# A decoder layer on 8 cores: the first loads and tile turns reordered, the last residual add moved to VectorE, late tiles' steps re-slotted

### Which function is being tuned?

```python
x = x + attn(layernorm(x))          # differential causal attention, 16 maps in 8 heads, rotary, rms norm
x = x + xattn(layernorm(x), ctx)    # scores = Q ctx.T / sqrt(512), softmax, times ctx
#       X = ln(Q + V_att); ffn = relu(X W1.T + b1) W2.T + b2; ln(ffn + X)
x = x + ffn(layernorm(x))           # int8: rows and columns scaled to 127, rounded, multiplied, scaled back
```

### Which lines change?

Five parts. The load of x tiles 2 and 3 is issued ahead of the rope table. ScalarE copies tile 0's turned rows (`hi_tile(0)`) and normalises tile 1 before it converts the first half of the weights, and VectorE follows in that order. For tile 7 VectorE adds x2, behind its own scaling of the product, where GpSimd added it. The step table, the lags of the late steps and the first context slot are changed. The semaphores of the hidden layer exist once for each buffer set, so that tiles may finish it in another order.

```diff
-CONTEXT_AT = (7, 10, 14, 18, 22, 28, 30, 36)
+CONTEXT_AT = (6, 10, 14, 18, 22, 28, 30, 36)
 # ON, PROJ, Q, SCORE, PROB, CROSS, XA, UP, HID, DOWN, Q8, INT8
 WHEN = [
-    (38, 40, 43, 46, 48, 51, 55, 57, 60, 63, 67, 72),
-    (47, 49, 52, 56, 57, 61, 63, 65, 68, 71, 75, 77),
-    (56, 59, 61, 64, 66, 70, 73, 75, 77, 82, 92, 94),
-    (62, 67, 70, 74, 76, 80, 82, 84, 86, 89, 99, 100),
-    (100, 102, 104, 105, 106, 108, 111, 113, 116, 121, 126, 127),
-    (101, 103, 105, 106, 107, 109, 112, 114, 117, 121, 126, 128),
-    (102, 104, 106, 107, 108, 110, 113, 116, 119, 122, 129, 142),
-    (103, 105, 107, 108, 109, 111, 114, 118, 120, 122, 134, 142),
+    (38, 40, 43, 46, 48, 51, 55, 57, 62, 63, 68, 72),
+    (46, 48, 52, 56, 57, 61, 63, 65, 68, 71, 76, 78),
+    (56, 59, 61, 64, 66, 70, 73, 75, 77, 82, 88, 90),
+    (58, 67, 70, 74, 76, 80, 82, 84, 86, 88, 96, 99),
+    (100, 102, 104, 105, 106, 107, 110, 113, 119, 121, 126, 127),
+    (101, 103, 105, 106, 107, 109, 112, 114, 120, 121, 127, 131),
+    (102, 104, 106, 107, 108, 110, 113, 115, 120, 122, 127, 131),
+    (103, 104, 106, 107, 109, 111, 114, 115, 121, 122, 137, 143),
 ]
-NORM_LAG, TOP_LAG, ROUND_LAG, CLIP_LAG = 4, 4, 5, 5
+NORM_LAG, TOP_LAG, ROUND_LAG, CLIP_LAG = 4, 5, 5, 6
+BY_VECTOR = (7,)
 ...
             load_matrix(2)
+            for t in range(2, 4):
+                load_x(t)
             sp.dma_start(rope_sb, rope.rearrange("(a p) t d -> p a t d", p=P)).then_inc(rope_loaded, 16)
-            for t in range(2, 6):
+            for t in range(4, 6):
                 load_x(t)
 ...
             def store(t):
-                sp.wait_ge(out_ready, t + 1)
+                if t in BY_VECTOR:
+                    sp.wait_ge(last_ready, 1)
+                else:
+                    sp.wait_ge(out_ready, t + 1)
 ...
-                        pe.wait_ge(hid_lo, t + 1)
+                        pe.wait_ge(hid_lo[s], uses(t) + 1)
 ...
             normalise_tile(0)
-            hi_half(0)
             hi_tile(0)
             normalise_tile(1)
+            hi_half(0)
+            hi_tile(1)
             hi_half(1)
-            hi_tile(1)
 ...
                 dve.scalar_tensor_tensor(main[s], prod_ps(t), lhs_scale[s], rhs_scale[:, :], op0=ALU.mult, op1=ALU.mult
                                          ).then_inc(prod_read[lane(t)], 1)
+                if t in BY_VECTOR:
+                    dve.wait_ge(prod_read[lane(t)], place(t, INT8, PRODS) + 1)
+                    dve.tensor_tensor(main[s], main[s], resid[s], ALU.add).then_inc(last_ready, 1)
 ...
+            lo_tile(0)
             lo_half(0)
-            lo_tile(0)
+            lo_tile(1)
             lo_half(1)
-            lo_tile(1)
 ...
-                    if n == at(t, INT8, 1):
+                    if n == at(t, INT8, 1) and t not in BY_VECTOR:
                         add_x2(t)
```

More of the change, by code:

```diff
@@ L354, in decoder_layer @@
             "scored expd multiplied o_copied o_turned head_sums_ready inv_ready ratio_ready minus_ready combined completed")
-        weight_centred, hid_hi, hid_lo = sems("weight_centred hid_hi hid_lo")
+        weight_centred = sem("weight_centred")
+        hid_hi, hid_lo = ([sem(f"{n}{i}") for i in range(SETS)] for n in ("hid_hi", "hid_lo"))
+        last_ready = sem("last_ready")
         c_loaded = [sem(f"c_loaded{i}") for i in range(2)]
@@ L934, in hidden @@
                 act.wait_ge(prod_read[lane(t)], n)
-                act.activation(turned_sb[s][:, 0], grouped(probs[s][:, 0:C], KC), ACT.Copy).then_inc(hid_hi, 1)
+                act.activation(turned_sb[s][:, 0], grouped(probs[s][:, 0:C], KC), ACT.Copy).then_inc(hid_hi[s], 1)
             def copy_integers(t):
@@ L1224, in lo_hidden @@
                 s = SET[t]
-                dve.wait_ge(hid_hi, t + 1)
+                dve.wait_ge(hid_hi[s], uses(t) + 1)
                 dve.tensor_tensor(turned_sb[s][:, 1], grouped(probs[s][:, 0:C], KC), turned_sb[s][:, 0], ALU.subtract
-                                  ).then_inc(hid_lo, 1)
+                                  ).then_inc(hid_lo[s], 1)
             def measure(name, t, src):
```

### Where does the old version spend its time?

One profiled execution on the slowest core, in us unless ns is written; L12 is line 12 of the kernel. 1 busy time (PEld: TensorE's weight loads), 2 busy tenths in 40 slices (PEclk: granted clock), 3 DMA queues, 4 the chain that ended last, 5 costly groups with the idle time before them and its releaser, 6 DMA issues.

```text
span 445.6 us, 6834 instructions; the slowest of 8 cores (441.5 to 445.6 us)
## 1 busy us (share of the span) xinstructions
PE 397.2 (89%) x2433; PEld 194.5 (44%) x2433; DVE 293.0 (66%) x562; ACT 196.0 (44%) x400; POOL 142.1 (32%) x189
## 2 busy tenths in 40 slices
PE   0979999996999999999999999999969979999715
PEld 0435555443444334445345344434335435468302
DVE  3799998763866576964458369275766434564894
ACT  4352553475666564464434433736521222217032
POOL 3045766433445321310220232121233210131444
PEclk9999999999999999999999999999979989999958
DMA  6717543399973753133020030020031000000002
GB/s 215 232 37 207 144 118 96 84 187 172 163 169 93 176 165 57 50 103 76 1 66 7 1 72 24 31 65 1 2 102 40 1 0 1 0 2 1 0 0 94
DMA packets 33409, 34.06 MB, mean 76 GB/s; under 512 B 5856, under 2 KB 24288, under 8 KB 33376
## 3 DMA queue, kind: packets, MB, share of 16 engines
q1 hardware_dynamic: 33376, 33.64, 30.1%
HBM read 27.33 MB, written 6.29 MB: 75 GB/s over the span
## 4 chain that ended last, share of the span: by engine, by line
PE 72%; DVE 12%; DMA 5%; ACT 4%; SPq 3%; issue 2%; POOL 1%; POOLq 0%; ACTq 0%; DVEq 0%
PE bank L664 13%; PE bank L763 9%; PE bank L747 9%; PE bank L705 7%; PE bank L571 7%; PE bank L646 6%; PE bank L719 5%; PE bank L582 3%; DMA shared<-in_x 3%; PE bank L694 3%; PE bank L771 2%; PE bank L671 2%; DMA attend_sb<-qk_scratch 2%; DVE small L1232 2%; PE bank L754 2%
## 5 line engine op out<-in xcount | busy, mean ns | idle before, releaser
L897 ACT ACTIVATE attend_sb<-bank 128x512 f32<-128x512 f32 (+1 forms) x192 | 83.7, 491 | 97.0 <-PE bank L648 54.7
L664 PE MATMUL bank<-attend_sb,v_all 128*64 128x512 f32 (+3 forms) x384 | 83.5, 515 | 0.0
L646 PE MATMUL bank<-attend_sb 128*128 128x512 f16 (+1 forms) x192 | 52.1, 332 | 3.2 <-DMA attend_sb<-qk_scratch 1.5
L1492 POOL TENSOR_TENSOR small<-small,eps 128x1 f32<-128x1 f32 x32 | 8.3, 259 | 120.1 <-DVE small L1234 119.8
L571 PE MATMUL bank<-shared 128*128 128x512 f16 x192 | 43.5, 385 | 0.0
L646 PEld LDWEIGHTS bank<-attend_sb 128*128 128x128 f16 x192 | 17.9, 98 | 36.9 <-ACT attend_sb L897 22.8
L1482 POOL TENSOR_TENSOR head_fac<-head_var,half 128x4 f32<-128x4 f32 x16 | 17.9, 1116 | 50.7 <-DVE head_var L1190 50.5
L747 PE MATMUL bank<-shared 128*128 128x512 f16 x144 | 32.1, 379 | 0.2 <-DVE shared L1219 0.2
L763 PE MATMUL bank<-shared 128*128 128x512 f16 x144 | 32.1, 379 | 0.1
L664 PEld LDWEIGHTS bank<-attend_sb,v_all 128*64 128x64 f32 x384 | 19.2, 136 | 25.3 <-issue 21.1
L571 PEld LDWEIGHTS bank<-shared 128*128 128x128 f16 x192 | 19.1, 99 | 21.8 <-issue 1.3
(11 more groups left out here) (192 smaller groups left out, 727.2 us busy)
## 6 DMA issues: line engine op xcount, KB each, us to landing
attend_sb<-qk_scratch SPq DMA_DIRECT2D x160, 64.0 KB, 2.9
shared<-in_ctx SPq DMA_DIRECT2D x16, 256.0 KB, 6.2
qk_scratch<-shared SPq DMA_DIRECT2D x16, 256.0 KB, 4.7
shared<-in_x SPq DMA_DIRECT2D x14, 256.0 KB, 4.5
shared<-in_L_xattn_W_t SPq DMA_DIRECT2D x4, 512.0 KB, 5.0
out<-shared SPq DMA_DIRECT2D x6, 256.0 KB, 2.1
attend_sb<-in_L_attn_Wq_t SPq DMA_DIRECT2D x2, 512.0 KB, 7.1
attend_sb<-in_L_attn_Wk_t SPq DMA_DIRECT2D x2, 512.0 KB, 9.8
```

The lines of the kernel that those rows point to most:

```text
L646: last = pe.matmul(s_ps(n)[:, q0:CHUNK], key, qk[:, 0, m, q0:CHUNK], start=True, stop=not diagonal(p, j))
L664: last = pe.matmul(o_ps(p)[m * VD:(m + 1) * VD, q0:CHUNK], v_all[:, j, h * VD:(h + 1) * VD], probs_of(p, j, m), start=(j == 0), stop=(j == ...
L897: act.activation(probs_of(p, j, m), s_ps(n)[:, span(p, j):CHUNK], ACT.Exp, scale=MAP_SCALE).then_inc(expd, 1)
```

### What were the times without the change?

| what | value |
|---|---|
| time, median of 3 (lowest to highest) | 446.26 us (445.97 to 446.71) |
| the profiled execution: its time, the span of its slowest core | 447.35 us, 445.6 us |
| spans of the 8 cores | 441.5 to 445.6 us |
| busy PE / DVE / ACT / POOL | 397.2 / 293.0 / 196.0 / 142.1 us |
| 0 to 20 us: PE busy, DMA rate | 9.75 us, 241 GB/s |
| 120 to 330 us: PE busy | 202.35 of 210 us |
| 330 to 360, 360 to 390 us: PE busy, granted clock | 27.81 us at 0.92, 28.79 us at 0.94 |
| 390 to 420 us: PE busy | 30.00 of 30 us |
| 420 to 430 us: PE busy, DVE busy | 0.40 us, 9.55 us |
| 430 us to the end: PE, DVE, POOL busy | 6.97, 8.89, 5.82 us |

### What was predicted before the run?

TensorE was taken to bound most of the span, so only its waits could move: -1.1 + 0.3 - 0.7 - 0.3 + 0.5 = -1.3 us, giving 445.0 us, 8 times in 10 between 442.6 and 447.4 us.

### Did it help?

Change in run time: +0.46%.

The changed kernel takes 448.14 us (median of 10 executions; the kernel before, executed 10 times beside it, 446.88 us). The ratio is 1.0046 with a 95% interval of 1.0024 to 1.0069: about 2.0 us slower, where 1.3 us faster had been forecast. In some executions the cores of one die show a lower granted clock and the time is longer (four of the ten before, at 464.5 to 466.2 us, and one of the ten after, at 466.4 us); ratios leave these out, so they are not quotients of the medians given here, and in two later runs, where cores 0 to 3 were so in every execution, only cores 4 to 7 are compared.

The account below looks back on a forecast made before the run.

Parts of the forecast that it names:

- The tail: Kernel's end: VectorE's last add saves some 1.0 us, but the last product comes about 1.5 us later; net +0.5 us.
- The start: Start: x tile 2, loaded ahead of the 256 KB rope table, lands 1.1 us sooner and shortens the chain: -1.1 us.
- copying tile 0's rows ahead of the weights: Start: turning tile 0 before converting weights changes nothing, since the first product still needs both.
- Keys turned one slot sooner: Around 105 us: TensorE's wait for the first context tile starts about 1.2 us earlier, but a later load holds it: +0.3 us.
- Tiles 0 to 3 re-slotted: Slots of tiles 0 to 3, where TensorE has 7.65 of 210 us free: new places give -0.7 us.
- Late tiles: Late tiles: tile 5's 2.46 us exponentials wait goes, one of about 2.3 us opens for tile 4's: -0.3 us.
- The way to the other side: Slower case, 448.3 us: tail products at half clock cost 1.7 us, re-slotted tiles give nothing, key turn costs 1.2 us.

### Why was the prediction wrong?

The forecast was 445.0 us, 1.3 us faster; the kernel became 2.0 us slower (448.14 us, ratio 1.0046, interval 1.0024 to 1.0069).

**The main cause.** The new order of the last steps makes the last 16 us of the kernel 3.3 us longer (from VectorE's first scaling of a late tile to the end: 16.07 us before, 19.38 us after, mean of 8 cores), although VectorE's add at the very end saves 1.0 us of it. With only this order put back, and everything else of the change kept, the kernel took 446.39 us, 0.9947 of the kernel before (0.9922 to 0.9972); with only this order put into the kernel before, it took 452.89 us, 1.0116 of it (1.0079 to 1.0153; the kernel before took 448.70 us beside both). So the order costs about 1% of the time, and in the last stretch itself 4.1 us (19.38 against 15.29 us) and 4.5 us (20.54 against 16.07 us) in these two comparisons. All other parts of the change together gain some 2.4 us (0.53% of 446.9 us; the interval is 0.28 to 0.78%).

**What the order does.** It has two halves. With VectorE's half alone the last stretch is 17.08 us, with TensorE's half alone 17.09 us, against 15.29 us with neither and 19.38 us with both. So each costs 1.8 us by itself, and the two together 4.1 us (in time the kernels with one half stood at 0.9982 and 1.0000 of the kernel before, with intervals that overlap).

- VectorE scales tile 4's int8 product before it clips tiles 6 and 7. It stood 1.09 us waiting for that product, and tile 6's turn, which waits for the clipping, came 9.1 us after the stretch began, against 6.9 us with the clipping first and TensorE's order kept (on all 8 cores). In a queue that is served in order, a wait at its head is also paid by those behind.
- TensorE does tile 7's turn after the products of tiles 5 and 6. So tile 7's copy by ScalarE and its product can't hide behind another tile's product, and the three steps (0.63, 0.60 and 1.04 us) stand one after the other in front of the end. In the order before, both last tiles were turned, both copied, and both multiplied in one piece of 1.90 us.

**The steps of the prediction, one by one.**

- *The tail: tile 4's scaling now ahead of the clippings, the last product about 1.5 us later, less 1.0 us from VectorE's add: +0.5 us.* This is the step that failed. Measured are +4.4 us (the last scaling starts 15.38 us into the last stretch, not 11.00 us) and -1.0 us (4.02 us from there to the end, not 5.06 us), so +3.3 us. The add's gain was right, and so, nearly, was the wait of the clippings taken by itself: with it alone in place the last scaling comes 1.4 us later, on the five cores whose last products ran at full clock, than with the whole tail's order put back, and 2.0 us later in the mean of all 8. But only that wait had been counted, and TensorE's new order stood in the sum at nothing; alone it costs 1.8 us, and it makes the two together worse than their sum. The products of tiles 6 and 7 lost their pair, and what had been two pieces of eight products became four, then eight, then four. The products of tiles 4, 5 and 6 ran at half clock (four in 1.7 us between starts), where before on core 2 only the first eight did and the last eight took 1.90 us. And one clipping instruction of 0.29 us took 1.23 us, because GpSimd's add had been brought to the same moment.
- *The start: x tile 2 comes 1.1 us sooner, -1.1 us; copying tile 0's rows ahead of the weights changes nothing.* The size was near, by luck: the first scores came 0.8 us sooner, and with the start changed alone the mean span of cores 4 to 7 was about 0.9 us shorter. The reason was wrong. TensorE had waited for x tile 2 only on core 2 of the kernel before, 0.52 us; on the other seven cores it went from its first 48 products (11.5 to 13.2 us) straight to that tile's turn, before as after. What came sooner are these products: they start at 11.85 us instead of 12.52 us in the mean of the 8 cores (11.6 instead of 12.7 us on core 0). The wait ahead of x tile 3's turn went from 1.00 to 0.75 us, and that turn came 0.9 us sooner. On core 2 TensorE's wait for VectorE ahead of tile 1's turn went from 2.81 to 1.50 us with tile 0's rows copied first. So most of the gain seems to come from the part that was put at nothing; no run changed the loads alone.
- *Keys turned one slot sooner: +0.3 us.* Not borne out as a loss. TensorE's wait there was 2.5 us in the mean of the 8 cores before (0.5 to 3.8 us) and is 2.3 us after (0.0 to 4.3 us). It differs from core to core more than by the change.
- *Tiles 0 to 3 re-slotted: -0.7 us.* Right in direction, too small: from the first scores to the last head's turn 1.9 us went. In kernels timed on another chip the same stretch was 237.04 us with the old places and 235.02 to 235.78 us, in three of them, with the new ones. The forecast was a guess from the free time of TensorE, and no run took it apart further.
- *Late tiles: one wait of 2.46 us goes, one of 2.3 us comes, -0.3 us.* The swap came as said, with 2.46 us for 2.46 us. But the stretch became 0.4 us longer (103.39 us with the old places and 103.39 to 103.98 us with the new ones on the other chip, so no saving is seen there either). Tile 3's last product, which had filled a part of the wait for the last head's normalisation, was moved ahead of it; TensorE then stood 3.88 us in one piece (2.80 us before), and the next 12 products took 4.04 us in the mean of the 8 cores, where they had taken 3.26 us (5.30 and 3.57 us on core 2). That the half clock after this longer wait is what took back the saving is read from these rows; no run tried it alone.

The way to the other side was named in the prediction, at 448.3 us, close to the time measured, but slower was given one chance in four, and the case needed three things. The first came in part: tile 6's products ran at half clock on all cores, and tile 7's on two of the 8. The early key turn was to cost its full 1.2 us and the re-slotted tiles were to give nothing, and neither was so. That the time came out near it is luck.

### What carries over to other kernels?

At the end of a kernel nothing follows that could hide a wait, so price each queue's order step by step, engine by engine: an instruction that waits at the head of an in-order queue delays all behind it, and steps of two tiles that went in pairs (turn, turn, copy, copy, product, product) hide each other's latency, which a last tile left alone can't. When an instruction is moved, look at what its result releases on another engine and what that will run beside: here one scaling moved forward also moved GpSimd's add onto VectorE's clipping. And try a change of many parts in parts: here those apart from the tail's order were 0.5% faster than the kernel before, and the tail's order hid it.

### What did the runs show of the hardware?

**VectorE and GpSimd at the same moment.** VectorE's second clipping instruction (tensor_scalar, 128x512, float16 in and out, both in SBUF) takes 0.29 us in the kernel before, for tiles 4 to 7 on all 8 cores. In the changed kernel, tile 6's takes 1.23 us on all 8 cores, and only that one: it starts 0.29 us after GpSimd's float32 add of 1.37 us and ends 0.15 us after it. With the scaling put behind the clipping, so that the add comes later, it is back at 0.29 to 0.30 us on all 8 cores; with TensorE's order alone put back it stays at 1.23 us on all 8. The timeline of core 4 of the changed kernel shows the same as core 2:

```profile
428.62 1.37 POOL L1533 TENSOR_TENSOR shared<-shared 128x512 f32<-128x512 f32 x1 [6.09 <-DVE shared L1325]
428.91 1.23 DVE L1320 TENSOR_SCALAR attend_sb<-attend_sb 128x512 f16<-128x512 f16 x1
...
430.51 0.29 DVE L1320 TENSOR_SCALAR attend_sb<-attend_sb 128x512 f16<-128x512 f16 x1
```

The 0.94 us more fall into the 1.08 us in which the add still ran. The add, which began while VectorE's first clipping instruction was running, took 1.37 us, where the others take 1.26 or 1.27 us. The Trainium skill, on its page "SBUF — State Buffer", section "Who interferes with whom", offers the reason: tensor_scalar can run in a mode that takes the port pair which VectorE shares with GpSimd, the engine that issues first keeps the pair for its whole instruction, and the other "fully blocks". The trace agrees in the main, with 0.29 us alone and 1.23 us beside the add, though the instruction ended 0.15 us after the add and not the full 0.29 us.

VectorE's own last add (float32, 128x512) shows a smaller effect: it takes 0.69 us on all 8 cores of the changed kernel, and 0.99 to 1.01 us on all 8 with the tail's order put back, where GpSimd's add still runs when it starts.

**The clock after a wait.** TensorE's first four 128x512 products after its 11.86 us wait in the tail took 1.89 us, a step of 0.43 us; the last eight of the kernel before took 1.90 us, a step of 0.22 us (core 2 in both). In the changed kernel the granted clock was 0.50 from 420 to 430 us and 0.61 from 430 us on, and 0.56 from 433 to 438 us in the kernel before, where it then rose to 0.89. With its work spread out by waits, TensorE stayed at the lower of its two levels (1.2 GHz) for tiles 4, 5 and 6; on cores 0 and 1, and with the changed tail put into the kernel before on five of the 8 cores, even tile 7's four products ran at that level (1.89 us on core 2 there).
